# Turned probability blocks: one transfer out to DRAM and three back, in place of twelve from SBUF to SBUF

### What does this kernel compute?

```python
q = _split_heads(hidden_states @ w_q, HEADS)             # (2, 2048, 640) @ (640, 640)
k, v = _split_heads(text @ w_k, HEADS), _split_heads(text @ w_v, HEADS)
out_text = _merge_heads(_sdpa(q, k, v))                  # softmax(q k / sqrt(32)) v
k_ip, v_ip = _split_heads(ip_h @ w_k_ip, HEADS), _split_heads(ip_h @ w_v_ip, HEADS)
out_ip = _merge_heads(_sdpa(q, k_ip, v_ip, mask=mask_ip))
out = (out_text + IP_SCALE * out_ip) @ w_out + b_out
out = out + residual                                     # residual = hidden_states
```

### What does the change do?

The block of one unit (prob_t, 128 partitions x 6 KB) is written to a DRAM buffer in one transfer. Then three transfers, one for each block of keys, read it into prob_k, each with all four blocks of queries. The last block of keys is read with 16 rows instead of 13. The DRAM buffer has two halves, by the parity of the unit. SyncE issues the write where the moves stood, after the unit is turned, and the three reads at the start of the next step, ahead of the loads; before the reads it waits for the end of the write. VectorE's next transpose into the same half of prob_t now waits for the write and no longer for the moves into prob_k.

```diff
+        spill = nc.dram_tensor("spill", (2, P, KB, QT * HG * SQ), F32, kind="Internal").ap()
...
+        spilled = [sem(f"spilled{k}") for k in range(2)]
...
-            return 16 * QB * KB * (c // 2 + 1)
+            return 16 * KB * (c // 2 + 1)
...
-            def move(c):
+            def move_out(c):
 
                 sp.wait_ge(turned, c + 1)
+                if c >= 2:
+                    sp.wait_ge(moved[c % 2], moves(c - 2))
+                sp.dma_start(spill[c % 2], prob_t[:, c % 2, :, :, :].rearrange("p k n r -> p k (n r)")).then_inc(spilled[c % 2], 16)
+
+            def move_in(c):
+
+                sp.wait_ge(spilled[c % 2], 16 * (c // 2 + 1))
                 if c >= 2:
                     sp.wait_ge(o_made, c - 1)
                 for kb in range(KB):
-                    n = min(SQ, TOKENS - SQ * kb)
-                    for a in range(QB):
-                        sp.dma_start(prob_k[SQ * kb:SQ * kb + n, c % 2, a, :, :],
-                                     prob_t[SQ * a:SQ * a + n, c % 2, kb, :, :]).then_inc(moved[c % 2], 16)
+                    n = SQ if kb < 2 else SQ // 2
+                    src = spill[c % 2, :, kb, :].rearrange("(a k) e -> k a e", a=QB)[0:n, :, :]
+                    sp.dma_start(prob_k[SQ * kb:SQ * kb + n, c % 2, :, :, :].rearrange("p a n r -> p a (n r)"),
+                                 src).then_inc(moved[c % 2], 16)
...
             def step(c):
+                if exists(c - 1):
+                    move_in(c - 1)
                 for job in step_jobs(c):
                     load(job)
...
-                move(c)
+                move_out(c)
...
             def epilogue():
+                move_in(UNITS - 1)
                 residual(UNITS - BEHIND_OUT + 1)
...
                 if c >= 2:
-                    dve.wait_ge(moved[c % 2], moves(c - 2))
+                    dve.wait_ge(spilled[c % 2], 16 * (c // 2))
```

### What did one profiled run look like?

The page is one execution under the profiler, slowest core; times in us unless marked ns, Lnnn a source line. Parts: engine busy times, 40 slices in busy tenths (PEclk is TensorE's granted clock), DMA queues, the critical chain, the costliest instruction groups (busy, mean ns, idle before and its releaser), DMA issues.

```text
span 480.6 us, 10674 instructions
## 1 busy us (share of the span) xinstructions
PE 414.0 (86%) x4430; PEld 300.0 (62%) x4430; DVE 338.0 (70%) x457; ACT 130.6 (27%) x196; POOL 156.1 (32%) x128
## 2 busy tenths in 40 slices
PE   4997997798996999798988899799887999888647
PEld 3785875566674666475666676476665776565425
DVE  4496487768867788867677887776787887874213
ACT  4253333432213313322113322322214312111000
POOL 0247243643335422542325422543227223222000
PEclk9999799998998999997999899999998999989959
DMA  8989445454555544553455443554455435443344
GB/s 300 360 310 287 76 126 143 127 150 130 137 138 176 141 113 110 165 141 101 117 160 173 126 107 106 163 147 130 127 163 159 106 102 141 122 120 103 90 145 150
DMA packets 41888, 71.97 MB, mean 150 GB/s; under 512 B 10064, under 2 KB 10192, under 8 KB 41840
## 3 DMA queue, kind: packets, MB, share of 16 engines
q1 hardware_dynamic: 41840, 71.29, 52.4%
HBM read 35.53 MB, written 10.49 MB: 96 GB/s over the span
## 4 chain that ended last, share of the span: by engine, by line
SPq 78%; PE 8%; issue 6%; DMA 3%; DVE 3%; ACT 1%; DVEq 0%
SPq L256 67%; PE ps L617 5%; SPq L236 4%; SPq L267 4%; SPq L271 3%; PE ps L692 2%; DMA prob_k<-prob_t 1%; DMA res<-in_x 1%; DVE prob_t L518 1%; PE ps L662 1%; DMA stage<-in_w_q 1%; SPq L246 0%; PE ps L698 0%; DVE den L506 0%; DVE prob L499 0%
## 5 line engine op out<-in xcount | busy, mean ns | idle before, releaser
L352 POOL TENSOR_TENSOR prob<-prob,rden 128x1104 f32<-128x1104 f32 x40 | 82.2, 2055 | 229.6 <-DVE rden L511 229.6
L617 PE MATMUL ps<-o_hi,wo_hi 128*128 128x512 f32 x200 | 83.3, 417 | 19.9 <-DVE o_lo L524 18.4
L617 PE MATMUL ps<-x_hi,wq_hi 128*128 128x512 f32 x200 | 86.2, 431 | 6.1 <-DVE x_lo L579 6.1
L536 DVE SCALAR_TENSOR_TENSOR res<-ps,bias,res 128x512 f32<-128x512 f32 x37 | 27.7, 751 | 89.4 <-DMA res<-in_x 82.6
L617 PE MATMUL ps<-o_hi,wo_lo 128*128 128x512 f32 x200 | 82.0, 410 | 0.0
L617 PE MATMUL ps<-o_lo,wo_hi 128*128 128x512 f32 x200 | 81.8, 409 | 0.0
L617 PE MATMUL ps<-x_lo,wq_hi 128*128 128x512 f32 x200 | 81.8, 409 | 0.0
L617 PE MATMUL ps<-x_hi,wq_lo 128*128 128x512 f32 x200 | 80.7, 404 | 0.0
L662 PE MATMUL ps<-prob_k,v 77*32 77x512 f32 x320 | 44.8, 634 | 32.6 <-DMA prob_k<-prob_t 23.1
L390 ACT ACTIVATE prob<-prob 128x1232 f32<-128x1232 f32 x40 | 49.9, 1248 | 81.1 <-DVE prob L499 81.1
L518 DVE STREAM_TRANSPOSE prob_t<-prob 128x1536 f32<-128x1536 f32 x40 | 70.7, 1768 | 0.0
(11 more groups left out here) (55 smaller groups left out, 363.2 us busy)
## 6 DMA issues: line engine op xcount, KB each, us to landing
prob_k<-prob_t SPq DMA_DIRECT2D x320, 64.0 KB
stage<-in_x SPq DMA_DIRECT2D x38, 256.0 KB, 4.2
res<-in_x SPq DMA_DIRECT2D x37, 256.0 KB
out_tiles<-res SPq DMA_DIRECT2D x37, 256.0 KB, 3.2
prob_k<-prob_t SPq DMA_DIRECT2D x160, 26.0 KB
wk_raw<-in_w_k SPq DMA_DIRECT2D x5, 512.0 KB, 7.2
wki_raw<-in_w_k_ip SPq DMA_DIRECT2D x5, 512.0 KB, 6.6
wv_raw<-in_w_v SPq DMA_DIRECT2D x5, 512.0 KB, 6.9
```

What stands on the lines that cost most here:

```text
L352: nc.gpsimd.tensor_tensor(e[:, :, 0:TEXT], e[:, :, 0:TEXT], rden[:, par, 0, :].unsqueeze(2).to_broadcast([P, QT * HG, TEXT]), ALU.mult)
L536: nc.vector.scalar_tensor_tensor(out=tile, in0=ps[:, bank, :], scalar=bias[:, c % KD:c % KD + 1], in1=tile, op0=ALU.add, op1=ALU.add).then ...
L617: return nc.tensor.matmul(ps[:, bank, :], w[:, g, P * kt:P * kt + P], m[:, b, kt, :], start=(n == 0), stop=(n == 3 * KD - 1))
```

### How fast was the old version?

| | |
|---|---|
| median of 2 runs | 482.89 us (480.82 to 484.97) |
| profiled execution, its own time | 482.42 us |
| its span | 480.6 us |
| TensorE (PE) busy | 414.0 us, 86% |
| VectorE (DVE) busy | 338.0 us, 70% |
| ScalarE busy, GpSimd busy | 130.6 us, 156.1 us |
| granted TensorE clock, mean | 0.954 |
| DMA engines busy, data rate | about 0.44 to 0.55 of the time after the first 50 us, 150 GB/s over the span |
| chain that ended last, share of SyncE's queue | 78%, of it 67% the line of the 12 moves |

### Did it help?

Change in run time: -12.2%.

| | before | after |
|---|---|---|
| median | 482.89 us (478.68 to 485.25, 10 runs) | 423.73 us (421.12 to 426.49, 11 runs) |
| ratio, 95% interval | | 0.8782 (0.8747 to 0.8817) |
| profiled execution: time, span | 482.42 us, 480.6 us | 423.82 us, 422.0 us |

The account below looks back on a forecast made before the run. It took SyncE's issuing of transfers as the bound. Some 33 steady units gaining about 1.2 us each, 40 us, with waits, first units and tail considered, netted about 34 us: 449 us, 80% range 434 to 470 us.

Parts of the forecast that it names:

- The cause: Steady part: issuing transfers bounds the kernel, with 12 moves of a unit holding SyncE's queue for 8.26 us.
- TensorE's own time of 9.1 us a unit: Steady part: the 10.76 us between o products, of which 1.68 us is a wait for the moves, leaves about 9.1 us.
- the stretch on top of it: Steady units after the change: data traffic growing from about 1.4 to 2.2 MB may lengthen the period, allowed 9.1 to 9.9 us.
- the round trip through DRAM: Each unit: 5 us for the write and 5 to 6 us for the reads; 17 us against 18.2 us, just fitting.
- the sum: Whole kernel: steady gain of 40 us, with waits, first units and tail considered, nets about 34 us, giving 449 us.
- The gain of a steady unit: Steady part: some 33 units gain about 1.2 us each, 40 us less in all.
- 23.1 us of waits for the moves: TensorE, whole kernel: these waits for moved blocks were expected to go.
- 18.4 us of waits for o_lo: TensorE waiting for VectorE's results: part was expected to go, with part of SyncE's lag hidden in them.
- The end: Tail: little loss, since the last unit's write and reads cost as much as its 8.26 us of issues.
- The strongest way to the other side: Steady part: write and reads queue behind other traffic, over 16 us; period 11.2 us, about 500 us; slower by over 2%: 0.04.

### Why the kernel became faster, and why the prediction fell short

**Main cause.** The kernel before was limited by the time that SyncE needed to issue transfers, not by what the transfers moved. Twelve moves took 8.26 us of its queue, with residual, store and x loads behind them almost without a gap: in the steady part, from the tenth to the thirty-ninth unit, its issues cover 98% of the time, at 10.52 us a unit, while TensorE needed 9.00 us. With four issues in place of twelve the queue has 2.40 us of issues in a unit without x loads and is covered for 36% of the time, x loads included, and TensorE sets the pace at 9.00 us. Three runs show it. With a quarter of the bytes in the same twelve issues the time stayed at 478.9 us (ratio 0.999, 0.9948 to 1.0033), and the twelve still took 8.26 us. With the same twelve transfers between SBUF partitions, four of them issued by ScalarE, the kernel took 435.05 us against 480.77 us, a ratio of 0.9023, without taking the blocks through DRAM. With the DRAM path kept but twelve reads instead of three it took 513.76 us.

In the Trainium skill, the page "DMA: Bandwidth & Descriptors", section "Issuing engines are not separate DMA queues", says that issuing from several engines only saves the sequencer's time to start a transfer, "which is usually small relative to the DMA itself". The first half agrees with the run on two engines. The second half is no guide here: a 64 KB move holds the queue for 0.59 us, twelve moves for 8.26 us or more of a unit's 10.52 us, and that was the limit.

**The cause was named rightly.** The prediction read that the twelve moves hold SyncE's queue for 8.26 us, that other transfers follow without a gap, and that TensorE's wait of 1.68 us in front of an o product is one for these moves. The runs bear out all of it.

**TensorE's own time of 9.1 us a unit was right; the stretch on top of it did not come.** After the change the o products lie 9.00 us apart. The prediction allowed up to 9.9 us, because the round trip through DRAM just fitted: about 6 us from an o product to the end of the transpose, 11 us for write and reads, 17 us against two periods. The trace has 5.8 us from an o product to the end of that transpose; then 3.85 us until the reads are issued (the estimate was 5 us for the write), 0.9 us to the issue of the third read and about 4.6 us to its landing (the median in the page of the profile). That is 15.1 us against 18.0 us, so there are some 3 us of slack in that unit. In others the reads are issued up to 5.74 us after the write, and by the same sum about 1 us is left. It was enough between 130 and 370 us, where TensorE never waits for a read although the DMA engines are busy for 80% and more of the time.

**The step that failed is the sum.** It had three terms that the traces size otherwise.

- The gain of a steady unit was put at 1.2 us for 33 units, 40 us in all. It gives no working for the 1.2 us; they are about what a period in the middle of its 9.1 to 9.9 us leaves of the 10.76 us that it read in one unit. The stretch did not come: the mean went from 10.52 to 9.00 us, 1.52 us a unit, which is 44.0 us over the 29 periods between the tenth and the thirty-ninth transpose. The nine periods before them gained 2.3 us together; there the reads could be issued only 5.2 to 10.5 us after the write, and TensorE waited 10.5 us in all for them.
- The 40 us were then set off against 23.1 us of waits for the moves and part of 18.4 us of waits for o_lo, down to 34 us, with no row behind the subtraction. These waits are TensorE's side of the same difference in period and must be neither added nor subtracted again.
- The end was put at next to nothing, because the last unit's round trip costs about what its twelve issues did. That compared the way of the blocks alone. The end gained 12.2 us: the period before the last transpose fell from 15.16 to 8.27 us, and the time from the last transpose to the end of the kernel from 30.5 to 25.2 us. Before the change SyncE issued the last residual loads behind the twelve moves, and VectorE waited 8.26 us for one in front of the last transpose and 11.17 us for the next in front of an o_lo, for which TensorE then waited 9.6 us. After it the loads stand behind one write, and VectorE waits 2.3 us (for TensorE) and 4.6 us in these places, and TensorE waits for no o_lo.

2.3 + 44.0 + 6.9 + 5.3 us make up 58.5 of the 58.6 us between the two profiled spans. The forecast was 34 us. The largest part that it left out is the 12.2 us at the end.

**Where the gain sits on TensorE.** This is another way to divide the same 58.6 us, not an addition to it. TensorE's idle time fell from 480.6 - 414.0 = 66.6 us to 422.0 - 397.4 = 24.6 us, so 42 us. Of the waits for VectorE's o_lo (18.4 us in 7 waits) the prediction kept a part. They vanished. A likely reason, which no run separated, is that VectorE itself had been held up: its own wait for the residual loads, which SyncE issued behind the moves, fell from 82.6 us (33 times) to 4.6 us (once). The other 16.6 us are busy time for the same 4430 instructions, and the prediction had no term for them. Before, the granted clock fell to 0.50 (1.2 GHz) seven times between 100 and 435 us, each time next to a wait of TensorE of 1.3 us or more, and 7 to 10 products went through in the time of 12 or 13; the mean clock was 0.954. Not every such wait did it: after one of 3.0 us, which ended at 202.45 us, the clock stayed at 1.00. In the steady part after it is 1.00 throughout, and 0.984 in the mean. (1 - 0.954) x 2 x 480.6 = 44 us at the lower level became (1 - 0.984) x 2 x 422.0 = 14 us, and 30 us at half speed are worth some 15 us, which fits. It is still no term to add to the gain in period: the period before was that of SyncE's queue, which ran on without a gap through the slow stretch from 218 to 225 us. The Trainium skill, page "TensorE: Matmul & The Clock Gate", section "HAM oscillation — how this bites in real kernels", says that waits for DMA can put the array back to the slow clock over and over; the trace of the kernel before agrees for three of the seven falls, at 112.5, 217.5 and 272.5 us, which stand at waits of 1.3 to 1.9 us for the moved blocks; the other four stand at waits for VectorE.

**What the prediction missed in the diff.** The last block of keys went from 13 to 16 rows. With that change alone, still twelve moves between partitions from SyncE, the kernel took 458.43 us against 480.19 us (ratio 0.9521). An issue of 13 rows holds the queue for 0.76 us and one of 16 rows for 0.59 us. Since the queue was the limit, most of what the twelve moves saved came back: 0.57 us a unit of 0.77 us. The prediction says nothing of the extra rows. This gain and that of fewer issues are not added up, since both shorten the same queue, and with the whole change the queue is no longer the limit. What 13 rows would cost in the kernel after, no run shows.

**The strongest way to the other side** was that the reads queue up until the unit's period passes 11 us. It did not come with three reads. With twelve reads something near it did: SyncE issues for 6.3 us, then waits 3.96 us for the write, in a ring of its own program order: 10.37 us a unit without x loads, and 11.1 us in the mean. So with twelve reads the DRAM detour is a cost; it pays here because it lets three reads do the work of twelve.

**Still open.** The kernel with its moves issued by two engines stays 11 us above the kernel after (435.05 and 423.73 us, from different comparisons). In its trace TensorE waits 16.2 us for o_lo, 7.7 us of it once at the end, and ScalarE's work now stands behind issues, but no run separated these. Nor did any run show why some issues in the kernel before took up to 2.2 us; it was not their bytes.

### What carries over to other kernels?

Look at the queue that issues the transfers as at an engine: if its rows follow each other without a gap, count issues and the price of each, not bytes, before changing where data goes. Then read the gain as the mean period over many units before, minus the period of the next engine without its waits, once; waits and a low clock inside the old period are part of that difference. Work out the end of the kernel by itself, with everything that the issuing engine had in front of the last loads. Before adding a round trip, walk through the issuing engine's program order, since a wait for the trip's first half blocks everything behind it.

### What did the runs show of the hardware?

- The price of an issue hung on its kind, not on its bytes. A 64 KB transfer of 32 rows from SBUF to SBUF cost 0.59 us, with a quarter of the bytes 0.59 us as well, and with 16 rows 0.59 us. A 64 KB read from DRAM cost 0.42 us, a 256 KB read 0.43 us, and the 768 KB write to DRAM 0.34 us.
- 13 rows cost 0.76 us to issue and 16 rows 0.59 us. The Trainium skill, page "DMA: Bandwidth & Descriptors", section "Why a DMA increments its semaphore by 16 and not by 1", says that a transfer is spread over the largest number of engines, up to 16, that divides its rows, and that the issuing sequencer itself writes what is missing to the 16. That would be 13 engines and an extra write for 13 rows; the runs show the 0.17 us but not what it goes into.
- 32 MB more through the DMA engines (71.97 to 104.37 MB) cost no visible time in the steady part: TensorE was busy throughout from 150 to 350 us, with the DMA engines at 80 to 84%. In the first 120 us the same write of 768 KB took 7.8 us to land (median of 9) and its reads could be issued only 5.2 to 10.5 us after it, against 3.65 to 5.74 us from 127 us on.
